# Softmax row sums from three bfloat16 parts, in two halves per head

## The edit

The sums of a head are made in two halves of 512 queries. VectorE takes from the float32 sums their leading 16 bits (which are a bfloat16), and from the rest its leading 16 bits, so that three bfloat16 parts stand for one sum; TensorE adds the three products of each 128 queries in PSUM. `steps` puts the first half's job behind the next head's first scores and the second half's behind that head's first product with V; VectorE makes the subtractions around its biases. `psums` has one buffer in place of two. GpSimd copies the first 128 columns with a mask instruction instead of a multiplication by ones. The last head's second half stands ahead of the last split of `wo` on VectorE.

```diff
@@ -93,13 +93,13 @@
     if h == HEADS:
-        return ([("pv", u - LAG) for u in range(LAG)] + [("sum", 0)] + [("out", t) for t in range(NT)])
+        return ([("sum", 0)] + [("pv", u - LAG) for u in range(LAG)] + [("sum", 1)] + [("out", t) for t in range(NT)])
     more = h < HEADS - 1
     q = [[("q", n)] if more else [] for n in range(2)]
     k = [[("k", n)] if more and h % REP == REP - 1 else [] for n in range(2)]
     v = [("v", j) for j in range(NT // 2)] if h and h % (2 * REP) == 0 else []
     o = [[("out", t)] if h else [] for t in range(NT)]
-    total = [("sum", 0)] if h else []
+    total = [[("sum", half)] if h else [] for half in range(2)]
     s = [[("qk", u)] for u in range(NU)]
     c = [[("pv", u - LAG)] if h or u >= LAG else [] for u in range(NU)]
     x = [EXTRA.get((h, i), []) for i in range(9)]
...
@@ -109,8 +109,8 @@
         early, late = [q[0], []], [[], q[1]]
     else:
         early, late = q, [[], []]
-    return (x[0] + s[0] + early[0] + c[0] + x[1] + s[1] + early[1] + c[1] + v + x[2] + s[2] + total + o[0] + late[0]
-            + k[0] + x[3] + c[2] + o[1] + x[4] + s[3] + late[1] + o[2] + x[5] + k[1] + c[3] + o[3] + x[6] + s[4] + o[4]
+    return (x[0] + s[0] + total[0] + early[0] + c[0] + x[1] + s[1] + early[1] + c[1] + v + x[2] + s[2] + o[0] + late[0]
+            + k[0] + x[3] + c[2] + total[1] + o[1] + x[4] + s[3] + late[1] + o[2] + x[5] + k[1] + c[3] + o[3] + x[6] + s[4] + o[4]
             + o[5] + x[7] + c[4] + o[6] + o[7] + x[8])
...
@@ -161,6 +161,11 @@
     return found
+def sum_job(h, half):
+    return JOB[(h + 1, "sum", half)]
 def w_done(k):
     batch, kind, n = WEIGHTS[k]
...
@@ -269,7 +275,11 @@
         probs = sb("probs", [P, P_SLOTS, 1024])
         p_hi = sb("p_hi", [P, S_SLOTS, 1024], F32R)
         p_lo = sb("p_lo", [P, S_SLOTS, 1024], F32R)
-        psums = sb("psums", [P, 2, T])
+        psums = sb("psums", [P, T])
+        psums_1 = sb("psums_1", [P, 512])
+        psums_2 = sb("psums_2", [P, 512], BF16)
         probs_end = place[0]
         ctx_hi = sb("ctx_hi", [P, T], F32R)
         ctx_lo = sb("ctx_lo", [P, T], F32R)
...
@@ -321,6 +331,11 @@
         score_ps = ctx.enter_context(nc.psum_tensor("score_ps", [P, 2, 1024], F32))
         ctx_ps = ctx.enter_context(nc.psum_tensor("ctx_ps", [P, 2, 512], F32))
         work = ctx.enter_context(nc.psum_tensor("work", [P, 2, 512], F32))
+        def leading(ap):
+            return ap.bitcast(BF16).rearrange("p (n a) -> p n a", a=2)[:, :, 1]
         weight_ps = score_ps[:, :, :].rearrange("p a n -> p (a n)")
         match_ps, total_ps = ctx_ps[:, 1, 0:2 * E], ctx_ps[:, 0, 0:E]
...
@@ -547,11 +563,15 @@
                                    kt == (6 if qc else 0), kt == (7 if qc else 2), skip=True)
                 last.then_inc(pv_done, 1)
-            def sum_probs(i, h):
-                pe.wait_ge(p_added, (h + 1) * ADDS)
+            def sum_probs(i, h, half):
+                pe.wait_ge(psums_left_2, 2 * h + half + 1)
                 dst = bank(i)
-                for t in range(NT):
-                    last = mm(dst[:, t:t + 1], psums[:, h % 2, t * P:(t + 1) * P], ones[:, :], start=True, stop=True)
+                for t in range(4):
+                    q = slice(t * P, (t + 1) * P)
+                    all_q = slice((4 * half + t) * P, (4 * half + t + 1) * P)
+                    mm(dst[:, t:t + 1], leading(psums[:, all_q]), ones_b[:, :], start=True, stop=False)
+                    mm(dst[:, t:t + 1], leading(psums_1[:, q]), ones_b[:, :], start=False, stop=False)
+                    last = mm(dst[:, t:t + 1], psums_2[:, q], ones_b[:, :], start=False, stop=True)
                 last.then_inc(bank_filled, 1)
             def project_out(i, h, t):
...
@@ -650,7 +670,7 @@
                         pe.wait_ge(w_split_lo, w_of("v", h // REP) + 2)
                         project_v(i, w_hi, w_lo, n)
                     elif kind == "sum":
-                        sum_probs(i, h - 1)
+                        sum_probs(i, h - 1, n)
                     elif kind == "out":
                         project_out(i, h - 1, n)
                     elif kind == "ln":
...
@@ -1018,16 +1039,31 @@
                 return v.tensor_tensor(xt_lo[:, :, t * P:(t + 1) * P], src.rearrange("p (c n) -> p c n", c=DC),
                                        xt_hi[:, :, t * P:(t + 1) * P].bitcast(F32), ALU.subtract)
-            def invert(h):
-                i = JOB[(h, "sum", 0)]
+            def split_sums(h, half):
+                dve.wait_ge(p_added, h * ADDS + (11 if half else 4))
+                if h or half:
+                    dve.wait_ge(bank_filled, (sum_job(h, 0) if half else sum_job(h - 1, 1)) + 1)
+                own = psums[:, half * 512:half * 512 + 512]
+                v.tensor_tensor(psums_1[:, :], own, leading(own), ALU.subtract).then_inc(psums_left_1, 1)
+            def split_rest(h, half):
+                dve.wait_ge(psums_left_1, 2 * h + half + 1)
+                v.tensor_tensor(psums_2[:, :], psums_1[:, :], leading(psums_1[:, :]), ALU.subtract
+                                ).then_inc(psums_left_2, 1)
+            def invert(h, half):
+                i = sum_job(h, half)
                 dve.wait_ge(bank_filled, i + 1)
-                v.reciprocal(rinv[:, :], work[:, i % 2, 0:NT]).then_inc(bank_read, 1)
+                if h:
+                    dve.wait_ge(bank_read, EMPTIED[JOB[(h, "out", 4 * half + 3)]])
+                v.reciprocal(rinv[:, 4 * half:4 * half + 4], work[:, i % 2, 0:4]).then_inc(bank_read, 1)
             def add_out(h, t):
                 i = JOB[(h, "out", t)]
                 dve.wait_ge(bank_filled, i + 1)
-                if t == 0:
-                    dve.wait_ge(bank_read, EMPTIED[JOB[(h, "sum", 0)]])
+                if t % 4 == 0:
+                    dve.wait_ge(bank_read, EMPTIED[sum_job(h - 1, t // 4)])
                 if (h - 1) % H:
                     dve.wait_ge(bank_read, EMPTIED[JOB[(h - 1, "out", t)]])
                 elif t == 0:
...
@@ -1110,14 +1146,22 @@
                         split(unsplit)
                         unsplit = None
                     if kind == "qk":
+                        if n == 2 and h:
+                            split_rest(h - 1, 1)
+                        elif n == 3:
+                            split_sums(h, 0)
+                        elif n == 4:
+                            split_rest(h, 0)
                         bias(c)
+                        if n == 1 and h:
+                            split_sums(h - 1, 1)
                         unsplit = c - 1 if c else None
                     elif kind in ("q", "k"):
                         rotate((h, kind, n))
                     elif kind == "v":
                         split_v(h, n)
                     elif kind == "sum":
-                        invert(h)
+                        invert(h - 1, n)
                     elif kind == "out":
                         add_out(h, n)
                     elif kind == "ln":
...
@@ -1199,11 +1243,13 @@
             for h in range(HEADS):
                 work_through(h, steps(h))
             split(HEADS * NU - 1)
+            split_sums(HEADS - 1, 1)
+            split_rest(HEADS - 1, 1)
             dve.wait_ge(wo_split_hi, HEADS)
             v.tensor_tensor(wo_lo[:, :], wo_in[:, :], wo_hi[:, :].bitcast(F32), ALU.subtract).then_inc(wo_split_last, 1)
-            work_through(HEADS, steps(HEADS)[:LAG + 1])
+            work_through(HEADS, steps(HEADS)[:LAG + 2])
             def apply_mask(e):
                 dve.wait_ge(mask_in[e % n_masks], 16 * (e // n_masks + 1))
...
@@ -1348,7 +1394,7 @@
                 pool.wait_ge(masked, h * MASKS + MASK_RANK[u])
             def add_probs(h, k, q0, q1, a, b_=None):
-                sums = psums[:, h % 2, q0:q1]
+                sums = psums[:, q0:q1]
                 if h * ADDS + k > 1:
                     pool.wait_ge(p_added, h * ADDS + k - 1)
                 if b_ is None:
...
@@ -1360,13 +1406,13 @@
                 def pr(unit, c0, c1):
                     return probs[:, (h * NU + unit) % P_SLOTS, c0:c1]
+                if u in (0, 2) and h:
+                    pool.wait_ge(bank_filled, sum_job(h - 1, u // 2) + 1)
                 if u == 0:
-                    if h > 1:
-                        pool.wait_ge(bank_filled, JOB[(h - 1, "sum", 0)] + 1)
                     add_probs(h, 1, P, 512, pr(0, P, 512), pr(0, 512, 896))
                     pool.wait_ge(p_added, h * ADDS + 1)
-                    p.tensor_tensor(psums[:, h % 2, 0:P], pr(0, 0, P), ones[:, :].to_broadcast([P, P]), ALU.mult
-                                    ).then_inc(p_added, 1)
+                    p.affine_select(out=psums[:, 0:P], in_=pr(0, 0, P), compare_op=ALU.is_ge, fill=0.0, base=0,
+                                    pattern=[[1, P]], channel_multiplier=-1).then_inc(p_added, 1)
                     add_probs(h, 3, 384, 512, pr(0, 896, 1024))
                 elif u == 1:
```

(11 more changed lines are left out.)

## The computation

```python
q, k = rope(x @ Wq), rope(x @ Wk)          # 16 and 4 heads of 128
scores = einsum('bhtd,bhsd->bhts', q, k) + alibi
scores = 30 * tanh(scores / sqrt(128) / 30)
probs = softmax(where(causal, scores, -inf), axis=-1)
x = x + einsum('bhts,bhsd->bhtd', probs, v) @ Wo + bo
...
top1_w, top1_idx = max(softmax(norm(x) @ router_w.T)), argmax(...)
w_q = clip(round(weight / 0.5), -1, 1) * scale
out = x + where(top1_idx == e, norm(x) @ (w_q * mask_e).T * top1_w, ...)
```

## Baseline

| | before |
|---|---|
| time, median of three | 1194.59 us |
| profiled execution: its own time, span | 1195.59 us, 1193.8 us |
| TensorE busy | 1116.9 us, 94% of the span |
| VectorE busy | 938.6 us, 79% |
| GpSimd busy | 832.1 us, 70% |
| ScalarE busy | 646.9 us, 54% |
| mean granted TensorE clock | 0.981 of full speed |

### Its profile

One profiled execution on the slowest core, in us unless ns is written; L12 is line 12 of the kernel. 1 busy time (PEld: TensorE's weight loads), 2 busy tenths in 40 slices (PEclk: granted clock), 3 DMA queues, 4 the chain that ended last, 5 costly groups with the idle time before them and its releaser, 6 DMA issues. The chain is left out here.

```text
span 1193.8 us, 15854 instructions
## 1 busy us (share of the span) xinstructions
PE 1116.9 (94%) x5551; PEld 890.3 (75%) x5551; DVE 938.6 (79%) x1250; ACT 646.9 (54%) x833; POOL 832.1 (70%) x839
## 2 busy tenths in 40 slices
PE   4989999999999998889999999999999988779996
PEld 4878888888888887788888888888887777344443
DVE  7778888885888997758888888688887777877773
ACT  3476566664666666545666666556676655311110
POOL 3697888785878885587888888667976555135552
PEclk9999999999999998999999999999999999889998
DMA  5020000001000000000200000100000207758871
GB/s 194 19 90 26 27 18 19 18 27 37 18 18 27 19 19 18 18 27 19 96 28 18 26 19 27 27 19 18 27 19 18 80 9 296 316 205 307 305 275 38
DMA packets 31150, 84.63 MB, mean 71 GB/s; under 512 B 6871, under 2 KB 7383, under 8 KB 26848
## 3 DMA queue, kind: packets, MB, share of 16 engines
q1 hardware_dynamic: 22416, 66.23, 16.5%
q0 software_dynamic: 7168, 12.60, 3.1%
q10 hardware_dynamic: 1488, 4.78, 1.0%
HBM read 79.40 MB, written 16.78 MB: 81 GB/s over the span
## 5 line engine op out<-in xcount | busy, mean ns | idle before, releaser
L1355 POOL TENSOR_TENSOR psums<-psums,probs 128x512 f32<-128x512 f32 (+3 forms) x256 | 265.7, 1038 | 74.7 <-ACT probs L761 60.3
L758 ACT ACTIVATE probs<-probs 128x1024 f32<-128x1024 f32 (+1 forms) x160 | 155.9, 975 | 177.8 <-DVE probs L990 177.3
L996 DVE TENSOR_TENSOR p_lo<-probs,p_hi 128x1024 fp32r<-128x1024 f32 (+1 forms) x160 | 194.9, 1218 | 19.7 <-ACT p_hi L771 19.0
L1037 DVE SCALAR_TENSOR_TENSOR acc<-work,rinv,acc 128x512 f32<-128x512 f32 x248 | 179.6, 744 | 31.7 <-PE work L489 31.1
L771 ACT ACTIVATE p_hi<-probs 128x1024 fp32r<-128x1024 f32 (+1 forms) x160 | 155.0, 969 | 68.3 <-POOL probs L1345 48.0
L761 ACT ACTIVATE probs<-probs 128x1024 f32<-128x1024 f32 (+1 forms) x160 | 156.2, 976 | 5.2
L487 PE MATMUL ctx_ps<-p_hi,v_hi 128*128 128x512 f32 (+3 forms) x384 | 131.4, 342 | 7.6 <-DVE p_lo L996 7.3
L487 PE MATMUL work<-xt_hi,w_hi 128*128 128x512 f32 x320 | 129.7, 405 | 6.3 <-DVE xt_lo L1018 4.2
L487 PE MATMUL score_ps<-q_hi,k_hi 128*128 128x512 f32 (+3 forms) x384 | 133.4, 348 | 0.3 <-POOL k_lo L1333 0.3
L488 PE MATMUL score_ps<-q_lo,k_hi 128*128 128x512 f32 (+3 forms) x384 | 133.3, 347 | 0.0
L489 PE MATMUL score_ps<-q_hi,k_lo 128*128 128x512 f32 (+3 forms) x384 | 133.2, 347 | 0.0
(11 more groups left out here) (148 smaller groups left out, 2383.6 us busy)
## 6 DMA issues: line engine op xcount, KB each, us to landing
mask<-masks_dram SPq DMA_DIRECT2D x32, 1024.0 KB, 8.5
w_in<-w_dram SPq DMA_DIRECT2D x45, 256.0 KB, 2.7
wo_in<-wo_dram SPq DMA_DIRECT2D x32, 256.0 KB, 2.7
rows_scratch<-acc SPq DMA_DIRECT2D x2, 2048.0 KB, 8.4
rows_scratch<-late_rows ACTq DMA_DIRECT2D x2, 2048.0 KB, 15.7
acc<-x_dram SPq DMA_DIRECT2D x1, 2048.0 KB, 8.4
acc<-x_dram SPq DMA_DIRECT2D x6, 256.0 KB, 6.0
weight_t<-weight_dram SPq DMA_DIRECT2D x1, 1024.0 KB, 5.2
```

The costliest lines, as they stand in the source:

```text
L758: f(probs[:, s, 0:w_], probs[:, s, 0:w_], ACT.Tanh, scale=1.0 / (TANH_CAP * DH ** 0.5)).then_inc(tanhed, 1)
L996: v.tensor_tensor(p_lo[:, s, 0:w_], probs[:, c % P_SLOTS, 0:w_], p_hi[:, s, 0:w_].bitcast(F32), ALU.subtract).then_inc(p_split_lo, 1)
L1037: v.scalar_tensor_tensor(out=to, in0=work[:, i % 2, :], scalar=rinv[:, t:t + 1], in1=tile, op0=ALU.mult, op1=ALU.add).then_inc(bank_read, 1)
L1355: p.tensor_tensor(sums, sums, a, ALU.add).then_inc(p_added, 1)
```

## Forecast, written ahead of the run

The prediction took TensorE to bound the heads. Cheaper sums -13, second start +3, late banks +3 and the end +1 gave -6 us, so 1188 us, range 1176 to 1202.

## On the chip

Run time went up by 5.6%.

The changed kernel takes 1262.08 us (median of 4 runs, 1260.04 to 1263.8) against 1195.64 us before in the same comparison: a ratio of 1.0555, interval 1.0529 to 1.0581. The prediction was 1188 us, range 1176 to 1202.

A forecast was written before the change was run, and what follows sets the result against it.

The forecast's parts named there:

- four subtractions: VectorE, each head: 512 columns, about 0.69 us each, 2.8 us, fitting into some 4.8 us of idle time.
- TensorE's cheaper sums: TensorE, each head's row sums: 24 bfloat16 products take 1.28 us instead of 1.70, saving 0.42 us, 13 us over 32 heads.
- banks that come free late: TensorE's banks, emptied by VectorE with less slack: 3 us in all allowed for late ones.
- The new order: Row sums split into two jobs per head: priced only at a second start, 3 us in all.
- second start: TensorE, sums split into two jobs: some 0.1 us a head, 3 us in all.
- a microsecond saved on TensorE is a microsecond saved: Heads: TensorE bounds them, so its saving per head shows in full, as long as VectorE keeps up.
- The end: After GpSimd's last additions: two subtractions before TensorE may sum, the 1.49 us wo split behind them; about 1 us lost.
- The way to a slower kernel that the prediction named: Heads: late banks and scores pass 0.7 us a head to TensorE, 22 us against 9 gained; about 1207 us; slower 0.22.

## Afterwards

### Why the prediction was wrong

The main cause is the four subtractions that VectorE gained per head: without them, and with all else as changed, the kernel took 1213.3 us where the changed kernel takes 1262.1, 48.8 us of a loss of 66.4. The rest: the second half's job between two output projections 21.4 us, the one buffer of sums in place of two 9.6, and TensorE's cheaper sums -13.4. Each is the step from one measured kernel to the next, so that with -0.3 for moving the first half they add up (to 66.1) by construction; in another order of steps the prices could differ.

- **The four subtractions, forecast to fit into VectorE's idle time, with 3 us in all for banks that come free late.** This is the step that failed, twice. Their size: I took 0.69 us from an undisturbed subtraction; they took 1.06 and 1.15 us on average, 141.8 us in all, because with two operands in SBUF they and GpSimd's instructions hold each other up (0.68 us when one starts just ahead of a GpSimd addition, which then takes 1.80 in place of 1.30; 1.38 us when it starts inside a GpSimd split). With passes that read one operand, at the same places behind the same waits, each kept to 0.69 us and the kernel took 1231.5 us, 30.6 less. The Trainium skill, SBUF — State Buffer, section "SBUF: two separate sides", says that a VectorE instruction with two SBUF inputs and a GpSimd instruction that reads SBUF take turns at a shared port pair, the first for its whole length; the traces here agree (VectorE's subtraction p_lo took 1.22 us when 0.03 us ahead of a GpSimd split, 2.36 when 0.02 behind). And their effect: idle time summed over a head, 4.8 us, is not room. In the sixth head, an ordinary one, VectorE was busy for 23.02 of 26.58 us; the forecast 2.8 us on top would have left it below that, but in the changed kernel it is busy for 27.68 of 28.11 us. TensorE, which may run only two banks ahead, waited 47.6 us over the heads for VectorE's output additions where it had waited 7.5; without the subtractions it waited 19.7. Cut to 64 columns, with their waits kept, the subtractions cost only 7.9 us; so it is their length, not the standing behind GpSimd's additions. But even passes of the forecast length cost 18.2 us and not 3.
- **The new order, priced at a second start for the second job and no more.** The order was the second miss. Put between two output projections, the second half's job takes the other bank, so that the next projection waits for the bank of the one before it, 0.29 us in the sixth head; and there the shift lets GpSimd's weight split win against p_lo by 0.02 us, behind which comes another wait of 0.75 us. Putting that one job back took the kernel without subtractions from 1203.7 to 1182.3 us; how the 21.4 us divide between the two waits no run shows. The first half's place, which was moved as well, and the second start, forecast at 3 us, cost nothing that the runs show.
- **One buffer of partial sums in place of two** was not in the sum. GpSimd may then not start adding up a head's second half before TensorE has summed the last head's, which stands behind the key projections: the eighth head, one of the seven with these, is 0.77 us longer, and the kernel without subtractions 9.6 us.
- **TensorE's cheaper sums, forecast to save 13 us**, less the 3 for the second start. The size per head was wrong, the outcome nearly right by accident. TensorE saves 1.08 us a head, 35 us, because the bfloat16 products start 0.026 us apart where I took 0.053. I had halved the time of a float32 pass because the recorded weight loads halve (192 to 97 ns); the starts came four times as close. The Trainium skill, TensorE: Matmul & The Clock Gate, section "Weight-path perf modes — Fast Weight Load (FWL) and DoubleRow", has a mode for weight loads of 128 columns in types other than float32, measured at about twice the speed. No run here has these loads without it, so whether it is behind the 0.026 us is not shown. The other half of this step, that a microsecond saved on TensorE is a microsecond saved, held in ten of 31 heads (the sixth went from 26.58 to 25.56 us). Heads with key projections gained at most 0.09 us: the eighth went from 31.47 to 31.49, although TensorE had been busy for all of it, and what else sets its length is not shown. Of 35 us, 13.4 arrived.
- **The end, forecast at 1 us.** From the end of GpSimd's last additions to the first output addition it took 2.83 us before (1011.92 to 1014.75) and 3.94 us after (1077.25 to 1081.19). The size held, though not its parts: the sums between took 0.3 us where they had taken 1.8, and the split of wo behind the two subtractions 0.68 us, not 1.49.
- **The way to a slower kernel that the prediction named**, banks that come free late, was the right one, but priced at a quarter of 2.8 us a head, 1207 us. The subtractions' own 48.8 us are 1.5 us a head, a third of the 4.4 us that they take.

### What to carry to other kernels

VectorE, at 84% with a deadline every few microseconds (two banks), had no room here for nearly a fifth more work (141.8 us on 756): before loading such an engine, look at the stretch in which it runs without a gap. Price an instruction with two SBUF operands on VectorE beside a busy GpSimd by its disturbed length, and put the colliding ones where the engine with slack loses. A small job that takes a turn of a two-bank ring is better placed where both neighbours have long been emptied than between two jobs that follow each other closely.

### What the runs showed of the hardware

Bfloat16 products of one column with a new weight load each went at one per 0.026 us, float32 passes at one per 0.106. Subtractions of 64 columns took 0.52 and 0.49 us on average beside GpSimd, and 0.21 us at the least, so that more than half of the average is waiting and not work. And two engines' starts 20 to 30 ns apart decided which of two instructions doubled, at the same place in one head after another: in one trace p_lo took 2.36 us when 0.02 us behind a GpSimd split, in another 1.22 us when 0.03 us ahead and the split 2.33. So a shift of a fraction of a microsecond in the order could cost or give back most of a microsecond a head:

```profile
L1047 DVE TENSOR_TENSOR psums<-psums 128x64 f32<-128x64 f32 x64 | 33.3, 520 | 5.1 <-POOL psums L1401 5.1
L1052 DVE TENSOR_TENSOR psums<-psums 128x64 bf16<-128x64 f32 x64 | 31.0, 485 | 0.7
```

These are the subtractions cut to 64 columns, in the listing of their run.
